# Expert gates of a mixture layer: from a matmul that spreads them over the hidden rows to repeated rows read from memory and a product on GpSimd

## The chip, the cores and the metric

One Trainium2 chip, of which the kernel uses one core. The metric is the time of one execution on the device in microseconds (us). TensorE is called PE below, VectorE DVE, ScalarE ACT, GpSimd POOL and SyncE SP.

## The reference, cut to what matters

A decoder of four layers works on x of 8 x 100 x 256 (T = 800 tokens). Each layer has self-attention, cross-attention and a feed-forward part. In layers 0, 1 and 3 the latter is a mixture of experts, all experts computed for all tokens and weighted by a gate that is zero where the expert was not chosen; layer 2 has a single dense one. For the mixtures (8 experts of 512, 16 of 176, 8 of 176 hidden units):

```python
for e in range(E):
    g = h @ w_gate[e].T
    u = h @ w_up[e].T
    out = jax.nn.silu(g) * u @ w_down[e].T
    y = y + cw[:, e:e + 1].astype(x.dtype) * out
```

## The kernel before, in words

Hidden units stand in partitions. All experts of a layer are laid end to end and cut into tiles of 128 hidden units: 32 tiles in L0_ffn, 22 in L1_ffn, 11 in L3_ffn. The dense L2_ffn has 8 tiles and goes the same way without gates. The 800 tokens are two halves of 400 columns (NT), n = 0 and 1. A half tile has the number t = 2m + n, m being the tile. Float32 values are split into a high and a low float16 part, so each product takes three matmuls for each 128 rows of the inner dimension.

Per half tile PE makes gate(t) (6 matmuls, bank 4 or 7), up(t) (6, bank 5) and "spread" (1, bank 6, L1698): a matmul of `expert_of`, a 0/1 matrix with a scale, by the gates, which writes to each hidden row the gate of that row's expert. Later come 6 matmuls of fall(t), the down product, summed in banks 0 to 3 over all tiles. The order on PE is written out: while fall(t) is made for tile m, gate, up and spread are already made for t + 2, that is tile m + 1. One such step of gate, up, spread, fall is called a half step here, and its columns of work are the same in each. Loops over pairs of tiles run in `over_tiles`; tile 0 and 1 and the last one or two are written out.

On ACT a half tile is the Silu (L1762), and then the cast of the hidden values to float16 (`hid_h`, L1771), which waits for semaphore `hid`. Between them, at n = 0, comes the cast of the next tile's gate and up weights (L1746), and behind the cast, at n = 1, that of the next down weights (L1752). ACT takes them in this order: the Silu of t + 1 stands behind the `hid_h` cast of t.

On DVE a half tile is prod = Silu result x up (L1821), hid = prod x spread gates (L1825), and hid_l = hid - hid_h (L1830); the low parts of the weights follow (L1798, L1803). fall(t) waits for hid_l(t). POOL does nothing in these layers. SP loads the weights of tile m into one of two buffers, a tile or two ahead.

Ahead of the tiles, the router makes logits (L1509), after a wait for the load of `expert_of` (semaphore `extra`); DVE ranks them and makes the gates of `choose`; PE turns them over (L1517), ACT copies them as float16 (`keep_gates`, L1531), and the first spread can go.

Of the kernel before, what the change touches and what calls it, by code (L numbers as in the profile page):

```python
# [19 lines left out]
T = B * S  # L20
P = 128
# [1457 lines left out]
class Router:  # L1479
# [3 lines left out]
    def __init__(self, k, ctx, name, experts, kind, top):  # L1483
        def sb(nm, shape, dt=F32):
            return ctx.enter_context(k.nc.sbuf_tensor(f"{name}_{nm}", shape, dt))

        self.k, self.name, self.E, self.kind, self.top = k, name, experts, kind, top
        E = experts
        self.wr = sb("wr", [P, DC, E])
        self.lower = sb("lower", [S, E, E])  # L1490
        self.score, self.ex = sb("score", [S, B, E]), sb("ex", [S, B, E])
        self.gt, self.eq = sb("gt", [S, B, E, E]), sb("eq", [S, B, E, E])
        self.rank, self.gate = sb("rank", [S, B, E]), sb("gate", [S, B, E])
        self.best, self.total = sb("best", [S, B]), sb("total", [S, B])
        self.high = sb("high", [S, B, E], F16)
        self.parts = sb("parts", [S, B, 2 * E])
        self.s = k.sems("router", ("loaded", "scored", "step", "less", "exped", "split", "turned", "gates"))

    def loads(self, sp):
        a, s = self.k.a, self.s  # L1500
# [12 lines left out]
    def turn(self, pe):  # L1513
        k, E, s = self.k, self.E, self.s
        pe.wait_ge(s["split"], 1)
        for b in range(B):
            ins = pe.transpose(k.banks[0:2 * E, 1 + b // 4, (b % 4) * S:(b % 4 + 1) * S], self.parts[:, b, :],  # L1517
                               k.ident[0:S, 0:S])
        ins.then_inc(s["turned"], 1)
        pe.wait_ge(s["gates"], 1)  # L1520

    def exponentials(self, act):
        s = self.s
# [55 lines left out]
def over_tiles(eng, tiles, tile):  # L1579

    full = (tiles - 1) // 2
    tile(0, 0, True, False)
    tile(0, 1, False, False)
    with eng.Fori(1, full) as i:
        tile(i, 0, False, False)
        tile(i, 1, False, False)
    tile(full, 0, False, tiles % 2 == 1)
    if tiles % 2 == 0:
        tile(full, 1, False, True)


class FeedForward:


    def __init__(self, k, ctx, name, tiles, down, experts=0, scales=False):
# [12 lines left out]
        self.hid_h, self.hid_l = sb("hid_h", [P, 2, NT], F16), sb("hid_l", [P, 2, NT], F16)  # L1608
        self.yT = sb("yT", [P, DC, T])
        if experts:  # L1610
            self.expert_of = sb("expert_of", [P, tiles * P], F16)
        if scales:
            self.sc_g, self.sc_u, self.sc_d = sb("sc_g", [P, tiles]), sb("sc_u", [P, tiles]), sb("sc_d", [P, DC])
        self.s = k.sems("ffn", ("gu0", "gu1", "dn0", "dn1", "extra", "scaled", "src_high", "src_low", "gu_high", "gu_low",
                                "dn_high", "dn_low", "gate", "up", "spread", "silu", "prod", "hid", "hid_high",
                                "hid_low", "down", "out", "turned", "added"))

    def load(self, sp, m, j, again):
        s, a = self.s, self.k.a
# [4 lines left out]
            sp.wait_ge(s["dn_low"], m - 1)  # L1624
        sp.dma_start(self.dn[:, j, :], self.down[m]).then_inc(s[f"dn{j}"], 16)

    def first_loads(self, sp):
        s, a, name = self.s, self.k.a, self.name
        self.load(sp, 0, 0, False)
        if self.experts:  # L1630
            sp.dma_start(self.expert_of[:, :], a[f"{name}_expert_of"]).then_inc(s["extra"], 16)
        if self.scales:
            for dst, nm in ((self.sc_g, "sc_g"), (self.sc_u, "sc_u"), (self.sc_d, "sc_d")):
                sp.dma_start(dst[:, :], a[f"{name}_{nm}"]).then_inc(s["extra"], 16)
        self.load(sp, 1, 1, False)


def feed_forward(f, src, normed_next=True, router=None):
# [7 lines left out]
    with nc.Block() as block:  # L1646
        @block.sync
        def _(sp):
            with sp.Fori(1, tiles // 2) as i:
                f.load(sp, 2 * i, 0, True)  # L1650
                f.load(sp, 2 * i + 1, 1, True)
            if tiles % 2:
                f.load(sp, tiles - 1, 0, True)

        @block.tensor
        def _(pe):
# [12 lines left out]
            def rise(i, j, n, begin):  # L1669

                risen_gate(i, j, n, begin)
                risen_up(i, j, n, begin)

            def risen_gate(i, j, n, begin):

# [10 lines left out]
            def up_alone(i, j, n, begin):  # L1686

                if not begin or n:
                    pe.wait_ge(s["prod"], 2 * (2 * i + j) + n)
                product(5, f.gu_h, f.gu_l, f.src_h, f.src_l,  # L1690
                        [((j, D + c * P), (c, n * NT)) for c in range(DC)], True, True).then_inc(s["up"], 1)

            def spread(i, j, n, begin):
# [8 lines left out]
            def risen_up(i, j, n, begin):  # L1702

                up_alone(i, j, n, begin)
                spread(i, j, n, begin)
# [10 lines left out]
            def tile(i, j, first, last):  # L1716

                for n in range(2):
                    if not last:
                        rise(*((i, 1) if j == 0 else (i + 1, 0)), n, False)  # L1720
# [20 lines left out]
        def _(act):  # L1741
# [12 lines left out]
            def tile(i, j, first, last):  # L1754
# [25 lines left out]
            if scales:  # L1780
                act.wait_ge(s["scaled"], 3)
                for m in range(tiles):
                    tile(m // 2, m % 2, m == 0, m == tiles - 1)
            else:
                over_tiles(act, tiles, tile)
            act.wait_ge(s["down"], 2 * tiles)
# [3 lines left out]
                                   scale=f.sc_d[:, c:c + 1] if scales else OUT_SCALE).then_inc(s["out"], 1)  # L1790
            if normed_next:
                act.preload_act_table(ACT.Sqrt)

        @block.vector
        def _(dve):
# [10 lines left out]
            def tile(i, j, first, last):  # L1806
                m = 2 * i + j
                following = (i, 1) if j == 0 else (i + 1, 0)
                for n in range(2):
                    t = 2 * m + n  # L1810
                    dve.wait_ge(s["silu"], t + 1)
                    dve.wait_ge(s["up"], t + 1)
                    if not first:
                        dve.wait_ge(s["hid_low"], t - 1)
                    if scales:
                        dve.scalar_tensor_tensor(hid[:, n, :], k.banks[:, 5, 0:NT], f.sc_u[:, bass.ds(m, 1)],
                                                 act_g[:, n, :], ALU.mult, ALU.mult).then_inc(s["prod"], 1)
                        dve.wait_ge(s["prod"], t + 1)
                        dve.sem_inc(s["hid"], 1)
                    else:  # L1820
# [486 lines left out]
def program(nc, args, out, first, stages):  # L2307
    k = Core()
    k.nc, k.a, k.kinds, k.used = nc, args, {}, []
    with ExitStack() as ctx:  # L2310
        def sb(nm, shape, dt=F32):
            return ctx.enter_context(nc.sbuf_tensor(nm, shape, dt))
# [38 lines left out]
        def mixture(name, experts, hidden, kind, top):  # L2351
            with ExitStack() as inner:
# [200 lines left out]
```

## Time and profile before

| what | value |
|---|---|
| median of 3 runs | 2617.93 us (2615.62 to 2618.33) |
| the profiled execution, its own time | 2624.93 us |
| span of the profiled execution | 2623.2 us |
| mean granted clock of TensorE | 0.916 of full speed |
| PE / DVE / ACT / POOL busy | 2326.5 / 1811.4 / 1162.7 / 1206.5 us |
| L0_ffn, L1_ffn, L3_ffn, about | 608 to 840, 1447 to 1627, 2522 to 2617 us |

The busy times are sums over all of the program's stages; in the mixture layers POOL stands at zero. Matmuls overlap in the profile: one of 400 columns is shown as 0.33 us long, while the next one starts 0.17 us after it.

### The profile page before, as it was taken

The numbers are of one execution on the slowest core, as the hardware profiler recorded it, in microseconds if no ns is written. First come the engines' busy times: TensorE is split into PE (matmuls) and PEld (weight loads), VectorE is DVE, ScalarE is ACT, GpSimd is POOL, SyncE is SP. The second block draws the span as 40 slices with busy tenths as digits, with TensorE's granted clock in tenths as the row PEclk, the third lists the DMA queues.
The fourth block names the chain that finished last, engine by engine and source line by source line (L and its number), as shares of the span: only waits on it lengthen the run. The fifth ranks groups of instructions, "written<-read, shape, count | busy, mean of one in ns | idle before, by whom it ended". The sixth has DMA issues, their size and how long they took to land. (4 is left out here: it accounts for less than half of the span.)

```text
span 2623.2 us, 43174 instructions
## 1 busy us (share of the span) xinstructions
PE 2326.5 (89%) x15622; PEld 1232.0 (47%) x15622; DVE 1811.4 (69%) x2541; ACT 1162.7 (44%) x2418; POOL 1206.5 (46%) x687
## 2 busy tenths in 40 slices
PE   4987999998998999799999798889799999882888
PEld 3553444454555556244444454456244445441455
DVE  7736777755665867778784665667777775459575
ACT  5454454553443434245454343333245455433353
POOL 1520787881000545287878000655268788124320
PEclk9966999997999989799999798989799999895789
DMA  3030000002221021000000122012000000101011
GB/s 88 1 92 22 1 1 1 1 1 61 63 60 46 1 66 50 1 1 1 1 1 1 59 60 63 12 51 63 8 1 2 1 1 1 45 26 23 16 41 45
DMA packets 70410, 71.03 MB, mean 27 GB/s; under 512 B 34134, under 2 KB 51634, under 8 KB 69782
## 3 DMA queue, kind: packets, MB, share of 16 engines
q1 hardware_dynamic: 70238, 68.73, 9.4%
q8 instruction: 109, 1.79, 0.3%
q14 instruction: 63, 0.52, 0.1%
HBM read 65.86 MB, written 2.69 MB: 26 GB/s over the span
## 5 line engine op out<-in xcount | busy, mean ns | idle before, releaser
L1343 ACT ACTIVATE L_xattn_pr<-banks 128x400 f32<-128x400 f32 x1056 | 475.0, 501 | 551.5 <-PE banks L1255 542.2
L1373 DVE TENSOR_REDUCE L_xattn_top<-banks 128x4 f32<-128x1928 f32 x210 | 443.1, 2110 | 199.7 <-PE banks L1214 199.7
L1202 POOL TENSOR_TENSOR L_xattn_total_w<-L_xattn_total_w,L_xattn_pr 128x800 f32<-128x800 f32 x288 | 542.1, 1882 | 58.7 <-ACT L_xattn_pr L1343 37.9
L1267 PE MATMUL banks<-L_xattn_pr,kv_tok 128*64 128x400 f32 x2112 | 445.3, 501 | 0.4
L1255 PE MATMUL banks<-L_xattn_q_hh,kv_hl 128*64 128x400 f16 x2112 | 362.7, 340 | 2.8 <-ACT L_xattn_pr L1343 2.8
L1255 PE MATMUL banks<-L_xattn_q_l,kv_h 128*64 128x400 f16 x2112 | 357.4, 335 | 0.0
L426 POOL MEMSET L_attn_v<- 100x4096 f32 x3 | 10.5, 3513 | 491.2 <-POOLq L137 491.2
L1255 PEld LDWEIGHTS banks<-L_xattn_q_hh,kv_hl 128*64 128x64 f16 x2112 | 117.5, 108 | 237.2 <-ACT L_xattn_pr L1343 145.6
L1665 PE MATMUL banks<-L_ffn_src_h,L_ffn_gu_h 128*128 128x400 f16 x584 | 198.6, 340 | 3.7 <-DVE L_ffn_src_l L1841 3.4
L1665 PE MATMUL banks<-L_ffn_src_l,L_ffn_gu_h 128*128 128x400 f16 x584 | 198.3, 340 | 0.0
L1214 PE MATMUL banks<-kv_hl,L_xattn_q_hh 64*128 64x482 f16 x498 | 161.2, 409 | 41.8 <-DVE L_xattn_top L1367 20.5
L1665 PE MATMUL banks<-L_ffn_src_h,L_ffn_gu_l 128*128 128x400 f16 x584 | 198.1, 339 | 0.0
L1396 DVE RECIPROCAL banks<-banks 128x100 f32<-128x100 f32 x192 | 138.4, 755 | 76.7 <-PE banks L1280 76.7
L1089 POOL TENSOR_TENSOR L_xattn_q_rot<-L_xattn_prod 96x800 f32<-96x800 f32 x64 | 120.0, 1875 | 114.8 <-DVE L_xattn_prod L1059 114.6
L1267 PEld LDWEIGHTS banks<-L_xattn_pr,kv_tok 128*64 128x64 f32 x2112 | 146.3, 136 | 56.2 <-ACT L_xattn_pr L1343 11.7
L1771 ACT CAST L_ffn_hid_h<-L_ffn_hid 128x400 f16<-128x400 f32 x146 | 76.6, 525 | 214.9 <-DVE L_ffn_hid L1825 196.3
L1199 POOL TENSOR_TENSOR L_xattn_total_w<-L_xattn_pr 128x800 f32<-128x800 f32 x48 | 90.3, 1881 | 171.5 <-ACT L_xattn_pr L1343 171.5
L1189 POOL TENSOR_TENSOR L_xattn_total_w<-L_xattn_total_w,L_xattn_part 128x800 f32<-128x800 f32 x48 | 90.1, 1877 | 153.3 <-DVE L_xattn_part L1414 151.4
L1414 DVE TENSOR_REDUCE L_xattn_part<-L_xattn_pr 128x400 f32<-128x1200 f32 x96 | 140.6, 1485 | 2.2 <-ACT L_xattn_pr L1343 2.2
L715 ACT ACTIVATE L_xattn_q_hh<-banks 64x400 f16<-64x400 f32 x192 | 95.5, 498 | 103.9 <-PE banks L998 90.2
L1214 PE MATMUL banks<-kv_h,L_xattn_q_hh 64*128 64x482 f16 x438 | 141.3, 394 | 0.0
L1255 PEld LDWEIGHTS banks<-L_xattn_q_l,kv_h 128*64 128x64 f16 x2112 | 120.6, 110 | 44.0 <-issue 12.7
(282 smaller groups left out, 4479.1 us busy)
## 6 DMA issues: line engine op xcount, KB each, us to landing
L_ffn_gu<-in_L_ffn_gu SPq DMA_DIRECT2D x73, 256.0 KB, 2.6
L_xattn_raw<-in_L_xattn_raw SPq DMA_DIRECT2D x32, 384.0 KB, 3.0
L_ffn_dn<-in_L_ffn_dn SPq DMA_DIRECT2D x65, 128.0 KB, 2.0
L_xattn_raw<-in_L_xattn_raw SPq DMA_DIRECT2D x16, 288.0 KB, 2.8
L_xattn_rkr<-in_L_xattn_rkr SPq DMA_DIRECT2D x48, 64.0 KB, 3.1
ctx_raw<-in_ctx SPq DMA_DIRECT2D x8, 352.0 KB
L_xattn_kct<-in_L_xattn_kct SPq DMA_DIRECT2D x16, 96.0 KB, 2.8
L_attn_wo<-in_L_attn_wo SPq DMA_DIRECT2D x4, 256.0 KB, 4.5
```

Of the source, the lines that this page charges most:

```text
L715: act.activation(self.k.q_hh[self.at(to, h, n)], self.got(row, bank), ACT.Copy, scale=scale)\
L1089: pool.tensor_tensor(q_rot[:, h % 2, n, :, :], prod[:, n, 0], prod[:, n, 1], ALU.add)\
L1199: pool.tensor_tensor(to, weights_of(LT * v), weights_of(LT * v + t), ALU.add).then_inc(sums, 1)
L1202: pool.tensor_tensor(to, to, weights_of(LT * v + t), ALU.add).then_inc(sums, 1)
L1214: return pe.matmul(k.banks[:, bank, 0:TOP], k.q_hh[rows, b, t * P:(t + 1) * P], keys[rows, at:at + TOP], start=True, stop=True)
L1255: ins = pe.matmul(k.banks[DL * o:DL * (o + 1), c, 0:NT], w, queries(q, b, of_half[o], c), start=n == 0, stop=n == 1)
L1267: ins = pe.matmul(k.banks[DL * c:DL * (c + 1), PV, 0:NT], values, weights[:, c * NT:(c + 1) * NT], start=t == 0, stop=t == LT - 1)
L1343: act.activation(weights_of(u)[0:m, c * NT:(c + 1) * NT], k.banks[0:m, c, 0:NT], ACT.Exp)\
L1373: dve.tensor_reduce(top3[:, 4 * p:4 * p + n], k.banks[:, TOPS:TOPS + n, 0:TOP], X, ALU.max)\
L1396: dve.reciprocal(at, at).then_inc(sem["recip"], 1)
L1414: dve.tensor_reduce(part[:, v % 2, at], pr[:, first:first + len(tiles), at].rearrange("p t n -> p n t"), X, ALU.add).then_inc(sem["parted" ...
L1665: ins = pe.matmul(k.banks[:, bank, 0:NT], w[:, cols[0], cols[1]:cols[1] + P], v[:, at[0], at[1]:at[1] + NT], start=start and p == 0, stop= ...
```

## The change

In tile 2 and all later ones of the three mixture layers the spread matmul is gone. Its place is taken by a buffer `weight` in which each hidden row holds its expert's 800 gates in float32. It is filled from memory: ahead of the tiles PE turns the float32 gates over once more (`turn_whole`, 8 transposes), ACT scales them into `whole` (`keep_whole`, 2 copies of experts x 400), SP stores them to memory (`store_whole`), and then for each tile two DMAs read one row repeated over the partitions (`load_weight`). POOL multiplies the Silu's result by them (`gated`), and DVE makes one product, gated x up, in place of two. The signal `hid` is then an increment of DVE's own, after a wait for its product. The up products alternate between banks 5 and 6. `expert_of` is loaded for two tiles only. Tiles 0 and 1 stay as they were.

```diff
-        self.s = k.sems("router", (... "turned", "gates"))
+        self.whole = sb("whole", [E, T])
+    def turn_whole(self, pe):
+        for b in range(B):
+            ins = pe.transpose(k.banks[0:E, 3 * (b // 4), (b % 4) * S:(b % 4 + 1) * S], self.gate[:, b, :], k.ident[0:S, 0:S])
+        ins.then_inc(s["turned_whole"], 1)
+    def keep_whole(self, act):
+        act.wait_ge(s["turned_whole"], 1)
+        for g in range(2):
+            act.activation(self.whole[:, g * NT:(g + 1) * NT], k.banks[0:E, 3 * g, 0:NT], ACT.Copy, scale=OUT_SCALE)\
+               .then_inc(s["whole"], 1)
+    def store_whole(self, sp):
+        sp.wait_ge(s["whole"], 2)
+        sp.dma_start(self.k.a[f"{self.name}_gates"], self.whole[:, :]).then_inc(s["stored"], 16)
+        sp.wait_ge(s["stored"], 16)
 # FeedForward
-            self.expert_of = sb("expert_of", [P, tiles * P], F16)
+            self.expert_of = sb("expert_of", [P, 2 * P], F16)
+            self.weight = sb("weight", [P, 2, T])
+            self.gated = sb("gated", [P, 2, NT])
+    def load_weight(self, sp, m):
+        ...
+        sp.wait_ge(s["hid"], 2 * m - 2)
+        for rows, of in ((slice(0, cut), e), (slice(cut, P), e if split == P else e + 1)):
+            sp.dma_start(self.weight[rows, m % 2, :], gates[of:of + 1, :].broadcast_to((rows.stop - rows.start, T)))\
+              .then_inc(s[f"weight{m % 2}"], 16)
 # SP
+            if experts:
+                f.load(sp, 2, 0, True)
+                router.store_whole(sp)
+                for m in range(2, tiles):
+                    if m > 2:
+                        f.load(sp, m, m % 2, True)
+                    f.load_weight(sp, m)
 # PE, tile 2 and later
+            def up_apart(i, j, n, first):
+                if first and n:
+                    pe.wait_ge(s["hid"], 4)
+                else:
+                    pe.wait_ge(s["prod"], 2 * (2 * i + j) + n - (0 if first else 1))
+                product(6 if n else 5, ...)
 # PE, ahead of the tiles
             spread(0, 0, 0, True)
+            if experts:
+                router.turn_whole(pe)
 # ACT, tile 0, ahead of the cast of the next weights (L1767)
                         router.keep_gates(act)
+                        router.keep_whole(act)
 # POOL, tile 2 and later
+                    pool.wait_ge(s["silu"], t + 1)
+                    if n == 0:
+                        pool.wait_ge(s[f"weight{j}"], 32 * i)
+                    pool.wait_ge(s["prod"], t - 1)
+                    pool.tensor_tensor(f.gated[:, n, :], act_g[:, n, :], f.weight[:, j, n * NT:(n + 1) * NT], ALU.mult)\
+                        .then_inc(s["gated"], 1)
 # DVE, tile 2 and later
+                        dve.wait_ge(s["gated"], t - 3)
+                        dve.tensor_tensor(hid[:, n, :], f.gated[:, n, :], k.banks[:, 6 if n else 5, 0:NT], ALU.mult)\
+                           .then_inc(s["prod"], 1)
+                        dve.wait_ge(s["prod"], t + 1)
+                        dve.sem_inc(s["hid"], 1)
```

## Rows read from the trace of the kernel before

**Rows 1.** Windows: length, busy us of each engine, granted clock, DMA share, GB/s.

```profile
656.00:721.60 65.60, 65.60 (x390) 37.96 (x388) 44.39 (x82) 29.42 (x62) 0.00 (x0) 1.00 0.22 62
```

**Rows 2.** The chain that ended last, L3_ffn: start, us, what.

```profile
2562.13 3.04 PE banks L1665 x18
2565.35 3.05 PE banks L1665 x18
```

**Rows 3.** Timeline of ACT and DVE in L0_ffn: start us, us, instruction.

```profile
701.23 0.57 DVE L1825 TENSOR_TENSOR L_ffn_hid<-L_ffn_prod,banks 128x400 f32<-128x400 f32 x1
701.83 0.52 ACT L1771 CAST L_ffn_hid_h<-L_ffn_hid 128x400 f16<-128x400 f32 x1 [1.78 <-DVE L_ffn_hid L1825]
702.26 0.41 ACT L1752 ACTIVATE L_ffn_dn_h<-L_ffn_dn 128x256 f16<-128x256 f32 x1
702.84 0.50 ACT L1762 ACTIVATE L_ffn_act_g<-banks 128x400 f32<-128x400 f32 x1 [0.17 <-PE banks L1665]
705.03 0.68 DVE L1798 SCALAR_TENSOR_TENSOR L_ffn_gu_l<-L_ffn_gu,L_ffn_gu_h 128x512 f16<-128x512 f32 x1
705.70 0.58 DVE L1830 TENSOR_TENSOR L_ffn_hid_l<-L_ffn_hid,L_ffn_hid_h 128x400 f16<-128x400 f32 x1
```

**Rows 4.** POOL: a group (busy, mean ns), and one line's durations (min/median/max ns).

```profile
L1202 POOL TENSOR_TENSOR L_xattn_total_w<-L_xattn_total_w,L_xattn_pr 128x800 f32<-128x800 f32 x288 | 542.1, 1882 | 58.7 <-ACT L_xattn_pr L1343 37.9
L2170 POOL TENSOR_TENSOR L_attn_rot<-L_attn_c_part,L_attn_s_part x8: 991/998/1417, 2342.1 to 2362.3; 100x384 f32<-100x384 f32 x8
```

**Rows 5.** Timelines across handovers: ACT to POOL, POOL to PE, DVE to ACT.

```profile
2386.28 1.04 ACT L2120 ACTIVATE L_attn_wave<-L_attn_apart 100x1024 f32<-100x1024 f32 x1
2387.46 3.04 POOL L2176 TENSOR_TENSOR L_attn_apart<-L_attn_ph 100x1024 f32<-100x1024 f32 x1 [1.31 <-ACT L_attn_wave L2120]
...
593.77 5.76 POOL L1202 TENSOR_TENSOR L_xattn_total_w<-L_xattn_total_w,L_xattn_pr 128x800 f32<-128x800 f32 x3
599.59 1.60 PE L1280 MATMUL banks<-L_xattn_total_w,ones 128*64 128x400 f32 x4 [3.25 <-POOL L_xattn_total_w L1202]
...
2284.92 0.63 DVE L1816 SCALAR_TENSOR_TENSOR L_ffn_hid<-banks,L_ffn_sc_u,L_ffn_act_g 128x400 f32<-128x400 f32 x1 [0.79 <-PE banks L1665]
2285.70 0.53 ACT L1771 CAST L_ffn_hid_h<-L_ffn_hid 128x400 f16<-128x400 f32 x1 [0.97 <-PE banks L1665]
```

**Rows 6.** Timeline of L3_attn, DVE and POOL side by side.

```profile
2351.05 0.55 DVE L2205 TENSOR_TENSOR L_attn_c_part<-L_attn_qk,L_attn_cos 100x384 f32<-100x384 f32 x1
2352.00 0.58 POOL L2164 TENSOR_TENSOR L_attn_s_part<-L_attn_qk,L_attn_sin 100x192 f32<-100x192 f32 x1
2354.30 0.95 DVE L2205 TENSOR_TENSOR L_attn_c_part<-L_attn_qk,L_attn_cos 100x384 f32<-100x384 f32 x1
2354.79 0.90 POOL L2164 TENSOR_TENSOR L_attn_s_part<-L_attn_qk,L_attn_sin 100x192 f32<-100x192 f32 x1
```

**Rows 7.** Timelines of PE at the starts of the three mixtures.

```profile
616.77 5.50 PE L1509 MATMUL banks<-L_ffn_wr,xnT 128*100 128x8 f32 x32 [3.96 <-DMA L_ffn_expert_of<-in_L_ffn_expert_of]
1454.68 5.51 PE L1509 MATMUL banks<-L_ffn_wr,xnT 128*100 128x16 f32 x32 [3.01 <-DMA L_ffn_expert_of<-in_L_ffn_expert_of]
2528.07 5.50 PE L1509 MATMUL banks<-L_ffn_wr,xnT 128*100 128x8 f32 x32 [1.36 <-DMA L_ffn_expert_of<-in_L_ffn_expert_of]
```

**Rows 8.** Timeline of L0_ffn from the first gates to tile 1.

```profile
627.35 0.85 PE L1517 MATMUL banks<-ident,L_ffn_parts 100*16 100x100 f32 x8 [0.25 <-DVE L_ffn_parts L1576]
628.25 0.81 ACT L1531 CAST gates<-banks 16x800 f16<-16x800 f32 x1 [3.41 <-PE banks L1517]
628.97 0.62 ACT L1746 ACTIVATE L_ffn_gu_h<-L_ffn_gu 128x512 f16<-128x512 f32 x1
630.79 0.34 PE L1665 MATMUL banks<-L_ffn_src_h,L_ffn_gu_h 128*128 128x400 f16 x1 [0.15 <-DVE L_ffn_gu_l L1798]
```

**Rows 9.** DMA issues: KB each, median us to landing.

```profile
L_ffn_gu<-in_L_ffn_gu SPq DMA_DIRECT2D x73, 256.0 KB, 2.6
L_ffn_expert_of<-in_L_ffn_expert_of SPq DMA_DIRECT2D x1, 1024.0 KB, 7.1
```

More of the change, by code:

```diff
@@ L1496, in __init__ @@
         self.parts = sb("parts", [S, B, 2 * E])
-        self.s = k.sems("router", ("loaded", "scored", "step", "less", "exped", "split", "turned", "gates"))
+        self.whole = sb("whole", [E, T])
+        self.s = k.sems("router", ("loaded", "scored", "step", "less", "exped", "split", "turned", "gates", "turned_whole",
+                                   "whole", "stored"))
     def loads(self, sp):
@@ L1582, in over_tiles @@
     tile(0, 0, True, False)
-    tile(0, 1, False, False)
+    tile(0, 1, False, False, True)
     with eng.Fori(1, full) as i:
@@ L1615, in __init__ @@
                                 "dn_high", "dn_low", "gate", "up", "spread", "silu", "prod", "hid", "hid_high",
-                                "hid_low", "down", "out", "turned", "added"))
+                                "hid_low", "down", "out", "turned", "added", "weight0", "weight1", "gated"))
     def load(self, sp, m, j, again):
@@ L1625, in load @@
         sp.dma_start(self.dn[:, j, :], self.down[m]).then_inc(s[f"dn{j}"], 16)
+    def load_weight(self, sp, m):
+        s, gates = self.s, self.k.a[f"{self.name}_gates"]
+        hidden = self.tiles * P // self.experts
+        e = m * P // hidden
+        split = min((e + 1) * hidden - m * P, P)
+        cut = split if split < P else P // 2
+        sp.wait_ge(s["hid"], 2 * m - 2)
+        for rows, of in ((slice(0, cut), e), (slice(cut, P), e if split == P else e + 1)):
+            sp.dma_start(self.weight[rows, m % 2, :], gates[of:of + 1, :].broadcast_to((rows.stop - rows.start, T)))\
+              .then_inc(s[f"weight{m % 2}"], 16)
     def first_loads(self, sp):
@@ L1630, in first_loads @@
         if self.experts:
-            sp.dma_start(self.expert_of[:, :], a[f"{name}_expert_of"]).then_inc(s["extra"], 16)
+            sp.dma_start(self.expert_of[:, :], a[f"{name}_expert_of"][:, 0:2 * P]).then_inc(s["extra"], 16)
         if self.scales:
@@ L1648, in _ @@
         def _(sp):
[L1649 to L1653, printed above, removed]
+            if experts:
[6 more added lines that the diff above has]
+            else:
+                with sp.Fori(1, tiles // 2) as i:
+                    f.load(sp, 2 * i, 0, True)
+                    f.load(sp, 2 * i + 1, 1, True)
+                if tiles % 2:
+                    f.load(sp, tiles - 1, 0, True)
         @block.tensor
@@ L1667, in product, with rise @@
                 return ins
-            def rise(i, j, n, begin):
-                risen_gate(i, j, n, begin)
-                risen_up(i, j, n, begin)
+            def rise(i, j, n, early):
+                risen_gate(i, j, n, False)
+                if early == 1 or not experts:
+                    risen_up(i, j, n, False)
+                else:
+                    up_apart(i, j, n, early == 2)
             def risen_gate(i, j, n, begin):
@@ L1690, in up_alone @@
                 product(5, f.gu_h, f.gu_l, f.src_h, f.src_l,
+                        [((j, D + c * P), (c, n * NT)) for c in range(DC)], True, True).then_inc(s["up"], 1)
+            def up_apart(i, j, n, first):
+                if first and n:
+                    pe.wait_ge(s["hid"], 4)
+                else:
+                    pe.wait_ge(s["prod"], 2 * (2 * i + j) + n - (0 if first else 1))
+                product(6 if n else 5, f.gu_h, f.gu_l, f.src_h, f.src_l,
                         [((j, D + c * P), (c, n * NT)) for c in range(DC)], True, True).then_inc(s["up"], 1)
@@ L1714, in fall, with tile @@
                 ins.then_inc(s["down"], 1)
-            def tile(i, j, first, last):
+            def tile(i, j, first, last, second=False):
                 for n in range(2):
                     if not last:
-                        rise(*((i, 1) if j == 0 else (i + 1, 0)), n, False)
+                        rise(*((i, 1) if j == 0 else (i + 1, 0)), n, 1 if first else 2 if second else 0)
+                    if first and n == 0 and experts:
+                        pe.wait_ge(router.s["whole"], 2)
                     fall(i, j, n, first, last)
@@ L1752, in high_dn, with tile @@
                 act.activation(f.dn_h[:, j, :], f.dn[:, j, :], ACT.Copy, scale=W_SCALE).then_inc(s["dn_high"], 1)
-            def tile(i, j, first, last):
+            def tile(i, j, first, last, second=False):
                 m = 2 * i + j
@@ L1782, in _ @@
                 for m in range(tiles):
-                    tile(m // 2, m % 2, m == 0, m == tiles - 1)
+                    tile(m // 2, m % 2, m == 0, m == tiles - 1, m == 1)
             else:
@@ L1792, in _, with tile @@
                 act.preload_act_table(ACT.Sqrt)
+        @block.gpsimd
+        def _(pool):
+            def tile(i, j, first, last, second=False):
+                if first or second:
+                    return
+                for n in range(2):
+                    t = 2 * (2 * i + j) + n
+                    pool.wait_ge(s["silu"], t + 1)
[4 more added lines that the diff above has]
+                        .then_inc(s["gated"], 1)
+            if experts:
+                over_tiles(pool, tiles, tile)
         @block.vector
@@ L1804, in low_dn, with tile @@
                    .then_inc(s["dn_low"], 1)
-            def tile(i, j, first, last):
+            def tile(i, j, first, last, second=False):
                 m = 2 * i + j
@@ L1810, in tile @@
                     t = 2 * m + n
-                    dve.wait_ge(s["silu"], t + 1)
+                    early = first or second
+                    if scales or early:
+                        dve.wait_ge(s["silu"], t + 1)
                     dve.wait_ge(s["up"], t + 1)
@@ L1817, in tile @@
                                                  act_g[:, n, :], ALU.mult, ALU.mult).then_inc(s["prod"], 1)
+                        dve.wait_ge(s["prod"], t + 1)
+                        dve.sem_inc(s["hid"], 1)
+                    elif not early:
+                        dve.wait_ge(s["gated"], t - 3)
+                        dve.tensor_tensor(hid[:, n, :], f.gated[:, n, :], k.banks[:, 6 if n else 5, 0:NT], ALU.mult)\
+                           .then_inc(s["prod"], 1)
                         dve.wait_ge(s["prod"], t + 1)
@@ L2361, in mixture @@
                 k.clear("router")
+        for name, experts in (("L0_ffn", 8), ("L1_ffn", 16), ("L3_ffn", 8)):
+            args[f"{name}_gates"] = nc.dram_tensor(f"{name}_gates", (experts, T), F32).ap()
         hadamard_down = nc.dram_tensor("L2_ffn_down", (FFN_TILES, P, D), F32).ap()
```

3 lines of the change are left out of this document (added).

## The prediction

> **What bounds the kernel now.** I read the windows first. In the middle of L0_ffn PE is busy for all of 65.60 us, 390 matmuls at full granted clock [rows 1]; DVE has 44.39 us of work, ACT 29.42, POOL none. So one matmul of 400 columns costs 65.60 / 390 = 0.168 us there, whatever length its record shows. The chain that ended last shows the same pace: a half step begins every 3.22 us and holds 18 matmuls, 3.04 us, with one more, the spread, in the gap [rows 2]. A tile therefore takes 38 x 0.169 = 6.43 us, and without its two spreads 36 x 0.169 = 6.09. As PE never waits, nothing but PE's work counts here now, and the 18% that POOL and the second product of DVE mean are free until they form a chain longer than PE's. The ACT and DVE timelines show how near such a chain is [rows 3]: `hid_h` (cast), then the cast of down weights, then the Silu of the next half tile, each in ACT's order; the Silu ended its wait on PE, that is, it had slack.
>
> **What is removed.** Spreads of tiles 2 and later: 30 + 20 + 9 = 59 tiles, 118 matmuls, 118 x 0.169 = 19.9 us, all of it on the path. If PE stays the bound, that is the gain of the steady part. One DVE product per half tile goes too, 0.57 us, off the path.
>
> **What is added: a chain through ACT, POOL, DVE and ACT.** The Silu of t + 1 stands on ACT behind the `hid_h` cast of t; that waits for hid(t); that now waits for POOL's gated(t), and that for the Silu of t. Everything from Silu to Silu is in series, and its sum is a lower bound of the half tile, though PE needs only 3.04 us. Before, the same circle was 0.50 + 0.57 + 0.57 + 0.43 and handovers, 2.2 us, hidden under PE's 3.21. The terms now:
> - Silu 0.50 [rows 3].
> - ACT to POOL: POOL began 0.14 after ACT's end (2387.32 to 2387.46) [rows 5]. Taken 0.14; bounds 0.04, as an engine's shortest handover (701.80 to 701.83) [rows 3], and 0.22, for two more waits whose value stands in a register.
> - POOL's product of 128x400 from SBUF alone is not in the trace. Nearest are 100x384 at 0.998 us median, 0.991 to 1.417, and 128x800 at 1.882 [rows 4]; the two give 0.0021 us per column, so 400 columns cost 0.998 + 16 x 0.0021 = 1.03. Taken 1.03; bounds 0.99 and 1.42.
> - POOL to DVE: POOL to PE took 0.06 (599.53 to 599.59) [rows 5]. Taken 0.07; bounds 0.03 and 0.15.
> - DVE's product 0.57 [rows 3].
> - DVE to ACT with the wait for its own product and the separate increment of `hid`: L2_ffn has this form, and there the cast began 0.15 after the product's end [rows 5]; a plain handover is 0.03. Taken 0.13; bounds 0.03 and 0.22.
> - From the start of the `hid_h` cast to the start of ACT's next instruction 0.43 [rows 3].
>
> Sum 0.50 + 0.14 + 1.03 + 0.07 + 0.57 + 0.13 + 0.43 = 2.87 per half tile, 5.74 per tile. Once per tile the cast of the down weights stands in the circle: 0.58 to the Silu's start where the Silu had still to wait for PE, so less than that, and 0.32 at the least (0.41 less the 0.09 by which ACT's instructions overlap) [rows 3]; taken 0.42. And once per tile POOL meets DVE at the port. In L3_attn DVE's product of two SBUF inputs takes 0.55 alone and 0.95 while POOL runs, and POOL's 0.58 becomes 0.90 when it begins 0.46 before DVE's end [rows 6]: who comes second waits, POOL for the overlap less about 0.14. Counted from the end of hid(t) at n = 0, DVE begins the low weights at about 0.2, after its own wait and increment, and hid_l 0.67 later, which ends at 1.4; POOL is ready at 0.13 + 0.43 + 0.50 + 0.14 = 1.2. So it loses some 0.09. At n = 1 DVE is done (1.6) as POOL comes (1.6). Circle: 5.74 + 0.42 + 0.09 = 6.25 us per tile. With all low bounds it is 2 x (0.50 + 0.04 + 0.99 + 0.03 + 0.57 + 0.03 + 0.43) + 0.32 = 5.5; with the high ones but POOL's 1.42, 6.9; with that too, 7.6. So it may be under PE's 6.09, or over today's 6.43. I take 6.25, as the middle rows are the nearest in form. PE's slack of about a half step doesn't help, since the last half tile's fall waits for the circle's end in any case. Steady gain: 59 x (6.43 - 6.25) = 10.6 us.
>
> The Trainium skill (GPSIMD Engine Reference, Elementwise — side-by-side cycle accounting) puts a two-input product on GpSimd at about 2.6 cycles an element against DVE's one, which speaks against moving it; 400 columns would be an estimated 0.87 us before dispatch, and the rows' 1.03 stands. Its page SBUF — State Buffer (Who interferes with whom) says that the one of the two that issues second is blocked for the whole of the other's instruction when DVE has two SBUF inputs; the rows of L3_attn agree in kind. If that befell each POOL product in full, the time would be that of the third rival.
>
> **The starts.** In all three mixtures the logits wait for the whole of `expert_of`, after PE idled 3.96, 3.01 and 1.36 us [rows 7]; it is 1 MB in L0_ffn and lands in 7.1 us, where 256 KB take 2.6 [rows 9]. Loaded for two tiles it is 64 KB and lands before x is turned. The change of blocks stays in each idle time, at most the shortest, 1.36; I take 0.75, an estimate between nothing and that: 3.2 + 2.25 + 0.6 = 6.05 us off. Against that, PE's 8 more transposes (0.85, as those of the gates) and ACT's two copies (about 0.5 each, overlapping: 0.95) with handovers stand ahead of ACT's cast of tile 1's weights, which began at 628.97 [rows 8]. It will begin at about 629.3 + 0.85 + 0.1 + 0.9 = 631.1; low parts from 631.8 to 632.45, first matmul of tile 1 at 632.5, not 630.79: 1.7 later, three times 5.1 us. Bounds: 0.9 if the copies are hidden, 2.5 at PE's lower clock. Net 1.0 us off.
>
> **The transfers.** Per tile two DMAs, 410 KB, issue when tile m - 2 is done and are wanted by POOL at the first half of tile m: two half steps and the way to POOL, 2 x 3.1 + 1.2 = 7.4 us later. Nearest rows: 256 KB in 2.6 us, 1 MB in 7.1 behind 384 KB [rows 9], so about 3.5 and at worst 7.1; hidden. SP puts the weights of tile m + 1 behind that wait; they are wanted 6 us later, at 2.6. If it were late, by a us, it would cost 59. The store to memory (2 to 4.5 us) ends about when tile 0 does. The waits of up, on prod or on `hid` 4, are half steps old. The drain at each end is 0.3 longer (POOL's product for one of DVE's, plus the increment), 0.9 in all. L2_ffn is unchanged.
>
> **Sum**, against the profiled execution's own 2624.93: -10.6 - 1.0 + 0.9 = -10.7. The median shown is 7.0 lower for the same kernel, so the change is taken from the median: 2617.9 - 10.7 = 2607.2.
>
> **The rivals.**
> - *PE stays the bound.* If POOL's handovers are 0.04 to 0.08 each and the cast of down weights costs 0.32, the circle is under 6.09 and PE stays full. For it: the shortest rows. Against: three register waits and a chain that must keep to them 118 times. Time: -19.9 - 1.0 + 0.9, 2598.
> - *The circle is about as long as the old tile*, 6.37 to 6.53: the gain is used up, 2613 to 2623. It needs 0.06 to 0.14 more per half tile than I took.
> - *The circle is slower than PE was.* Place: POOL's product between Silu and hid. Price: if it loses a whole instruction of DVE (0.4, as in L3_attn) in one half and 0.2 in the other, the tile is 6.25 + 0.5 = 6.75, +18.9 us, 2637. It decides from 6.43 + 0.1, that is 0.14 more per half tile. For it: 1.417 was seen for 100x384 [rows 4]. Against: the order on DVE leaves POOL's place nearly free, by the times above.
> - *The repeated rows land late.* The one source row is read 128 times, which no row here shows. From 7.4 us on every tile waits, over 2620.
>
> **How the numbers follow.** About what a measurement tells from no change is 0.2%, 5.2 us. Forecast case (circle between 6.12 and 6.36) 0.43; PE the bound 0.22; about equal 0.16; circle slower 0.15; rows late 0.04. The first two are faster, 0.65; the third is the same, 0.16; the last two are slower, 0.19. Time 2607 of the likeliest case, its own range 2601 to 2612. The range goes down to PE's bound with a better start, 2596, and up to a tile of 6.6 us, 2627, and leaves out 0.1 of the slower cases above and little below.
>
> **What the profile of the changed kernel would show.** In the windows of L0_ffn PE under 100%, about 6.09 / 6.25 = 97%, 6.25 us per tile; the waits list with Silu no longer waiting for PE but POOL waiting for ACT, DVE's product for POOL, `hid_h` for DVE; POOL's product at 1.03 mean. The logits 3.2 us sooner after x is turned, tile 1 later by 1.7. PE at 100% there means that the first rival holds; a POOL product with a mean over 1.2 the third; POOL waiting for a DMA the last. The prediction is wrong if the granted clock falls with PE's small waits, or if handovers to and from POOL aren't those of the rows.

## The result, and the profile after

The changed kernel takes 2591.88 us (median of 5 runs, 2590.0 to 2605.34) beside 2615.62 for the kernel before (5 runs, 2613.46 to 2618.33): ratio 0.9914, 95% interval 0.9896 to 0.9932, that is 22.5 us faster, between 18 and 27. The forecast was 2607 in a range of 2596 to 2627, so the time lies 4 us below the range. Of these 4, 2.3 are the starting point: the forecast took its change from 2617.9, where this comparison's median of before is 2615.62. The first rival, that PE stays the bound, is what happened.

Its profiled execution has an own time of 2605.34 and a span of 2603.4 at a mean clock of 0.907; the one of before here has 2624.93, 2623.2 and 0.916. First the windows, with the same columns as [rows 1]: one of the same 65.60 us, one of 100 us in L1_ffn.

```profile
656.00:721.60 65.60, 65.60 (x390) 37.93 (x389) 34.98 (x65) 30.66 (x66) 22.70 (x22) 1.00 0.48 135
1480.00:1580.00 100.00, 100.00 (x594) 57.84 (x592) 53.12 (x99) 46.32 (x100) 34.70 (x33) 1.00 0.44 131
```

PE again starts 390 matmuls in 65.60 us, the rate of before, and a tile now has 36 of them. `hid_h` casts mark the tiles best: from the first, at 655.95, to the 44th, at 786.99, it is 43 half tiles of 3.047, so 6.095 us per tile, not the 6.25 forecast. DVE lost a product per half tile, POOL has 22.7 us of them, and the DMA share went from 0.22 to 0.48. The waits, us in all, times, longest, from 656 to 787 us:

```profile
POOL L_ffn_gated L1866 <- ACT L_ffn_act_g L1822: 85.4, 43, 2.2
ACT L_ffn_hid_h L1832 <- DVEq L1904: 72.0, 44, 1.9
DVE L_ffn_hid L1901 <- POOL L_ffn_gated L1866: 42.6, 43, 1.1
```

This is the list the prediction described: POOL waits for ACT, DVE for POOL, `hid_h` for DVE, and no transfer. It names who waits, not what sets the pace. For that, the instructions of a tile in order of time, from the timelines of ACT, POOL and DVE, one after the other:

```profile
701.74 0.53 ACT L1832 CAST L_ffn_hid_h<-L_ffn_hid 128x400 f16<-128x400 f32 x1 [1.37 <-DVEq L1904]
702.31 0.51 ACT L1822 ACTIVATE L_ffn_act_g<-banks 128x400 f32<-128x400 f32 x1
704.66 0.53 ACT L1832 CAST L_ffn_hid_h<-L_ffn_hid 128x400 f16<-128x400 f32 x1 [1.84 <-DVEq L1904]
705.09 0.41 ACT L1812 ACTIVATE L_ffn_dn_h<-L_ffn_dn 128x256 f16<-128x256 f32 x1
705.43 0.50 ACT L1822 ACTIVATE L_ffn_act_g<-banks 128x400 f32<-128x400 f32 x1
707.90 0.53 ACT L1832 CAST L_ffn_hid_h<-L_ffn_hid 128x400 f16<-128x400 f32 x1 [1.45 <-DVEq L1904]
...
702.89 1.07 POOL L1866 TENSOR_TENSOR L_ffn_gated<-L_ffn_act_g,L_ffn_weight 128x400 f32<-128x400 f32 x1 [1.85 <-ACT L_ffn_act_g L1822]
706.18 1.03 POOL L1866 TENSOR_TENSOR L_ffn_gated<-L_ffn_act_g,L_ffn_weight 128x400 f32<-128x400 f32 x1 [2.22 <-ACT L_ffn_act_g L1822]
...
703.99 0.57 DVE L1901 TENSOR_TENSOR L_ffn_hid<-L_ffn_gated,banks 128x400 f32<-128x400 f32 x1 [0.93 <-POOL L_ffn_gated L1866]
707.24 0.57 DVE L1901 TENSOR_TENSOR L_ffn_hid<-L_ffn_gated,banks 128x400 f32<-128x400 f32 x1 [1.12 <-POOL L_ffn_gated L1866]
```

The circle closes with almost no slack. After the cast at 701.74 the Silu begins 0.57 later, where 0.43 is the least [rows 3]: it still waits a little for PE. After the cast at 704.66 ACT goes on without a gap. The handovers are short: 702.82 to 702.89 from ACT to POOL in one half, 705.93 to 706.18 in the other, 0.03 from POOL to DVE (703.96 to 703.99, 707.21 to 707.24), 0.10 and 0.09 from DVE to ACT (704.56 to 704.66, 707.81 to 707.90). All 118 of POOL's products, minimum, median and maximum in ns:

```profile
L1866 POOL TENSOR_TENSOR L_ffn_gated<-L_ffn_act_g,L_ffn_weight x118: 1028/1040/1134, 633.1 to 2587.5; 128x400 f32<-128x400 f32 x118
```

At the start of a mixture (answering to [rows 7, 8]):

```profile
609.08 5.47 PE L1511 MATMUL banks<-L_ffn_wr,xnT 128*100 128x8 f32 x32 [0.91 <-PEq L137]
619.61 0.85 PE L1519 MATMUL banks<-ident,L_ffn_parts 100*16 100x100 f32 x8
...
620.50 0.81 ACT L1553 CAST gates<-banks 16x800 f16<-16x800 f32 x1 [3.40 <-PE banks L1519]
622.44 0.88 ACT L1535 ACTIVATE L_ffn_whole<-banks 8x400 f32<-8x400 f32 x2 [1.12 <-PE banks L1528]
623.23 0.61 ACT L1806 ACTIVATE L_ffn_gu_h<-L_ffn_gu 128x512 f16<-128x512 f32 x1
...
624.62 0.34 PE L1709 MATMUL banks<-L_ffn_src_h,L_ffn_gu_h 128*128 128x400 f16 x1 [1.03 <-DVE L_ffn_gu_l L1875]
```

The idle time ahead of the logits is 0.91 in all three layers, so 3.05, 2.10 and 0.45 less, 5.6 in all. From the start of the gates' transposes to tile 1's first matmul it is 5.01 where [rows 8] have 3.44, 1.57 more; measured from the end of the transposes the three layers pay 1.6, 1.4 and 2.4, 5.4 in all. About 0.8 of the 2.4 belongs to this one execution. When the eight transposes of L3_ffn came, PE had been idle for 1.19 and 0.91 us with 0.85 of work between, and the granted clock was 0.50, the lower of its two levels (1.2 GHz), from 2523.4 to 2525.3. In the other profiled execution of the same kernel (the first run below) it was 1.00, the higher one (2.4 GHz), after 1.97 and 0.91 us of idle time. The transposes here, and there:

```profile
2523.71 1.54 PE L1528 MATMUL banks<-ident,L_ffn_gate 100*8 100x100 f32 x8
...
2509.25 0.85 PE L1528 MATMUL banks<-ident,L_ffn_gate 100*8 100x100 f32 x8
```

There the three layers pay 1.6, 1.4 and 1.6, 4.6 in all. The transfers (KB each, median us to landing; compare [rows 9]) take longer, with nobody waiting for them:

```profile
L_ffn_gu<-in_L_ffn_gu SPq DMA_DIRECT2D x73, 256.0 KB, 3.7
L_ffn_weight<-L_ffn_gates SPq DMA_DIRECT2D x86, 200.0 KB, 3.5
```

### The profile page after: what moved, and what is told of

Read it like the earlier page. It is cut to its first block and busy times, and to the rows that moved or that the text cites. A ratio compares the mean times of both kernels' runs of the same rounds, so it can differ in the third digit from the quotient of the medians.

```text
span 2603.4 us, 43092 instructions
## 1 busy us (share of the span) xinstructions
PE 2308.9 (89%) x15528; PEld 1222.4 (47%) x15528; DVE 1744.0 (67%) x2423; ACT 1159.4 (45%) x2424; POOL 1333.0 (51%) x805
## 5 line engine op out<-in xcount | busy, mean ns | idle before, releaser
L1866 POOL TENSOR_TENSOR L_ffn_gated<-L_ffn_act_g,L_ffn_weight 128x400 f32<-128x400 f32 x118 | 125.3, 1062 | 356.9 <-ACT L_ffn_act_g L1822 356.9
L1901 DVE TENSOR_TENSOR L_ffn_hid<-L_ffn_gated,banks 128x400 f32<-128x400 f32 x118 | 67.4, 571 | 118.1 <-POOL L_ffn_gated L1866 118.1
```

The lines of the kernel that those rows point to most:

```text
L1866: pool.tensor_tensor(f.gated[:, n, :], act_g[:, n, :], f.weight[:, j, n * NT:(n + 1) * NT], ALU.mult)\
```

## The experiments

Theory: PE is still the bound, because the circle through ACT, POOL and DVE is a little shorter than PE's 6.09 us. Rivals: my sum of 6.25 was right and the gain comes from elsewhere; or the circle is far shorter and never mattered. The runs were made in three jobs, on three chips, each beside the kernel before, which took 2617.14, 2616.70 and 2615.90 us there; ratios below are to that. Differences in us to the changed kernel are to its 2592.39 of the first job, so those of the later jobs also hold what the chips differ by.

### The changed kernel again, and its starts

> The changed kernel as it is, beside its variants on the same chip. Both theories: about 22 us below the kernel before, PE busy for 100% of the middle of L0_ffn, 6.09 us per tile.

2592.39 us, ratio 0.9910 (0.9888 to 0.9932), and 389 matmuls in the 65.60 us. As expected.

One part of the change alone, in the kernel before:

```
-  sp.dma_start(self.expert_of[:, :], a[f"{name}_expert_of"]).then_inc(s["extra"], 16)
+  sp.dma_start(self.expert_of[:, 0:2 * P], a[f"{name}_expert_of"][:, 0:2 * P]).then_inc(s["extra"], 16)
...
+  sp.dma_start(self.expert_of[:, 2 * P:], a[f"{name}_expert_of"][:, 2 * P:]).then_inc(s["rest"], 16)
```

> The kernel before with one part of the change alone: only the first two tiles' columns of expert_of are loaded ahead of the router's logits, the rest right behind the first weights. Spreads stay on PE. In the changed kernel's trace PE's idle time ahead of the logits fell from 3.96, 3.01 and 1.36 us to 0.91 each, 5.6 us in all. If those idle times are the load's alone, this kernel is 5.6 us faster than the one before (about 0.998 of it); if what came out of them is paid back behind the gates (the first weights of the layer wait in the same queue), 0 to 2 us. Of the steady part nothing should change: 6.43 us per tile.

2612.83 us, ratio 0.9978 (0.9968 to 0.9989), 5.8 us faster (2.9 to 8.4). Idle ahead of the logits 0.91 in each layer. The same part undone in the changed kernel:

```
-  self.expert_of = sb("expert_of", [P, 2 * P], F16)
+  self.expert_of = sb("expert_of", [P, tiles * P], F16)
...
-  sp.dma_start(self.expert_of[:, :], a[f"{name}_expert_of"][:, 0:2 * P]).then_inc(s["extra"], 16)
+  sp.dma_start(self.expert_of[:, :], a[f"{name}_expert_of"]).then_inc(s["extra"], 16)
```

> The changed kernel with expert_of loaded in full again ahead of the logits, the one part of the change that has nothing to do with gates or GpSimd. If the load alone made the logits wait, the idle times of 3.96, 3.01 and 1.36 us come back in place of 0.91 each: 5.6 us slower than the changed kernel. The rival, that the whole gain at the logits is spent again behind the gates, expects no difference.

2598.14 us, 5.75 above the changed kernel in the medians, ratio 0.9921 (0.9905 to 0.9938) against 0.9910; the intervals overlap, so this run alone wouldn't settle it. Its timeline does:

```profile
618.37 5.50 PE L1511 MATMUL banks<-L_ffn_wr,xnT 128*100 128x8 f32 x32 [3.94 <-DMA L_ffn_expert_of<-in_L_ffn_expert_of]
```

The idle times are 3.94, 2.88 and 1.20 again. So the rows give the load about 5.5 us, and the medians of the two runs 4.3 and 5.75; neither run shows that any of it is spent again behind the gates.

Then the transposes of all gates ahead of PE's wait for the gates, and ACT's copies behind its cast of tile 1's weights (the lines at their old places, not shown, are gone):

```
   ins.then_inc(s["turned"], 1)
+  self.turn_whole(pe)
   pe.wait_ge(s["gates"], 1)
...
   high_gu(*following, not first)
+  if experts and first and n == 0:
+      router.keep_whole(act)
```

> The changed kernel with the eight transposes of all gates put ahead of PE's wait for the gates, and ACT's two copies of them behind its cast of tile 1's gate and up weights. In the changed kernel from the gates' last transpose to tile 1's first matmul took 3.31, 4.11 and 4.13 us, where the kernel before took 1.73, 2.70 and 1.74: 5.4 us in all. If transposes and copies are what is paid there, this kernel gives back 4 to 5.4 us (about 2587 where the changed kernel takes 2592). If tile 1 waits for something else by then (weights, x), it gives nothing. If the later store and read-back makes tile 2 wait, GpSimd's first product waits for a transfer, and it loses instead.

2587.33 us, ratio 0.9876 (0.9858 to 0.9894), 5.1 us below the changed kernel in the medians (the two intervals, this and 0.9888 to 0.9932, overlap by a little). PE in L0_ffn:

```profile
614.20 0.86 PE L1519 MATMUL banks<-ident,L_ffn_parts 100*16 100x100 f32 x8
614.89 0.85 PE L1529 MATMUL banks<-ident,L_ffn_gate 100*8 100x100 f32 x8
617.64 0.34 PE L1710 MATMUL banks<-L_ffn_src_h,L_ffn_gu_h 128*128 128x400 f16 x1 [0.15 <-DVE L_ffn_gu_l L1875]
```

3.44 us from the gates' transposes to tile 1, as in the kernel before: the eight transposes run ahead of and beside ACT's cast of the gates, for which PE waits anyway. Its median is the lowest so far.

### Laying the circle bare

The circle is the series Silu, POOL's product, DVE's product, `hid_h` cast, next Silu. Here the up product of tiles 2 and later leaves out its low-weight part, so that PE needs less and can no longer hide the circle:

```
-  product(6 if n else 5, f.gu_h, f.gu_l, f.src_h, f.src_l, ...)
+  parts = [(v, c) for c in range(DC) for v in (f.src_h, f.src_l)]
+  for p, (v, c) in enumerate(parts):
+      ins = pe.matmul(k.banks[:, 6 if n else 5, 0:NT], f.gu_h[:, j, D + c * P:D + (c + 1) * P], ...)
```

> Takes PE's cover away to lay the circle through ACT, GpSimd and VectorE bare. The changed kernel, but for tiles 2 and later the up product leaves out its low-weight part (4 matmuls instead of 6 per half tile; this part of the computation is missing). PE then needs 32 x 0.169 = 5.41 us per tile. Theory (the circle is about 6.0 us, just under PE's 6.09): the tile shows 5.9 to 6.1 us in L0_ffn, so nearly nothing is gained although 11% of PE's work is gone: 59 x 0.1 = 6 us or less, PE under 100%. Rival 1 (my forecast's sum, 6.25): it would have shown already, so this kernel would be slower than the changed one. Rival 2 (the circle is far shorter, 5.5 or less): tile at 5.41 to 5.5, 59 x 0.6 = 35 to 40 us faster than the changed kernel.

2596.47 us, ratio 0.9927 (0.9906 to 0.9948), where the changed kernel has 0.9910 (0.9888 to 0.9932): a ninth of the steady part's matmuls gone, and no gain that can be seen. The window, and ACT and POOL over one tile:

```profile
656.00:721.60 65.60, 60.82 (x350) 33.20 (x348) 34.66 (x65) 29.02 (x66) 24.05 (x22) 1.00 0.43 130
```

```profile
705.88 0.53 ACT L1835 CAST L_ffn_hid_h<-L_ffn_hid 128x400 f16<-128x400 f32 x1 [1.96 <-DVEq L1907]
706.31 0.41 ACT L1815 ACTIVATE L_ffn_dn_h<-L_ffn_dn 128x256 f16<-128x256 f32 x1
706.62 0.48 ACT L1825 ACTIVATE L_ffn_act_g<-banks 128x400 f32<-128x400 f32 x1
709.00 0.53 ACT L1835 CAST L_ffn_hid_h<-L_ffn_hid 128x400 f16<-128x400 f32 x1 [1.37 <-DVEq L1907]
709.43 0.50 ACT L1825 ACTIVATE L_ffn_act_g<-banks 128x400 f32<-128x400 f32 x1
711.92 0.53 ACT L1835 CAST L_ffn_hid_h<-L_ffn_hid 128x400 f16<-128x400 f32 x1 [1.99 <-DVEq L1907]
...
707.27 1.04 POOL L1869 TENSOR_TENSOR L_ffn_gated<-L_ffn_act_g,L_ffn_weight 128x400 f32<-128x400 f32 x1 [2.09 <-ACT L_ffn_act_g L1825]
710.00 1.22 POOL L1869 TENSOR_TENSOR L_ffn_gated<-L_ffn_act_g,L_ffn_weight 128x400 f32<-128x400 f32 x1 [1.70 <-ACT L_ffn_act_g L1825]
```

Over 42 half tiles (casts at 657.38 and 784.70) the tile is 6.06 us, with PE needing 5.41. The Silu now follows its cast by 0.43, or by 0.31 behind the cast of down weights: nothing of it waits for PE. So the bare circle is 6.04 to 6.06, 0.03 to 0.05 under PE's 6.09. In this tile it adds up, from cast to cast: 0.43 + 0.31 + 0.48 + 0.17 + 1.04 + 0.03 + 0.57 + 0.09, then 0.43 + 0.50 + 0.07 + 1.22 + 0.03 + 0.57 + 0.10, in all 6.04 (each handover is from one instruction's end to the next one's start; DVE's products begin at 708.34 and 711.25). POOL's product is 0.19 longer in one half than undisturbed; DVE is then in `hid_l`, with two SBUF inputs, from 709.76 to 710.33.

The same with the gated product on DVE (its diff is that of the next section):

> The run with fewer matmuls (the up product of tiles 2 and later leaves out its low-weight part, PE needs 5.41 us per tile), with the gated product on VectorE. There the tile took 6.05, with GpSimd's products of 1.04 and 1.22 and its handovers in the circle. Theory (that circle is what held it): with 0.57 for each product the circle is about 4.8 us, PE is full again, the tile 5.41, 59 x 0.64 = 38 us faster than the run with fewer matmuls, about 2556 us. Rival (something else holds 6.05: transfers at twice the rate, VectorE's or ScalarE's other work): no or little difference, tile over 5.9.

2556.20 us, ratio 0.9781 (0.9754 to 0.9809), tile 5.415 us (casts at 657.30 and 784.56, 47 half tiles), and PE is full again:

```profile
656.00:721.60 65.60, 65.60 (x390) 37.93 (x389) 52.19 (x98) 34.71 (x72) 0.00 (x0) 1.00 0.49 148
```

It is 40 us below the run before it, and 2556 is what the theory asked. The transfers went on (DMA share 0.49), and ACT's and DVE's other work too. What held 6.06 was the way through POOL: its longer product, its handovers and the port that it shares with DVE.

### Lengthening the circle

A further product on POOL ahead of the gated one, its result unused:

```
+  pool.tensor_tensor(f.scrap[:, 0:16], act_g[:, n, 0:16], f.weight[:, j, n * NT:n * NT + 16], ALU.mult)
   pool.tensor_tensor(f.gated[:, n, :], act_g[:, n, :], f.weight[:, j, n * NT:(n + 1) * NT], ALU.mult)
```

> The changed kernel, with one more small product on GpSimd (128x16, result unused) ahead of each gated product. It lengthens the circle by what it takes, an estimate of 0.1 to 0.2 us per half tile, and adds no work to PE. Theory (circle about 6.0, slack of 0.1 per tile or less): tile 6.1 to 6.4 us, 5 to 15 us slower than the changed kernel, PE under 100%. Rival (circle of 5.5): no change, PE stays at 100%.

2613.28 us, ratio 0.9990 (0.9977 to 1.0003): two short extras per tile eat nearly the whole gain. Tile 6.46 (casts at 655.69 and 784.86, 40 half tiles), so 59 x (6.46 - 6.095) = 21.5, and 2613.28 is 20.9 above the changed kernel. POOL, two half tiles:

```profile
701.89 0.40 POOL L1867 TENSOR_TENSOR L_ffn_scrap<-L_ffn_act_g,L_ffn_weight 128x16 f32<-128x16 f32 x1 [1.70 <-ACT L_ffn_act_g L1823]
702.25 1.03 POOL L1868 TENSOR_TENSOR L_ffn_gated<-L_ffn_act_g,L_ffn_weight 128x400 f32<-128x400 f32 x1
705.46 0.22 POOL L1867 TENSOR_TENSOR L_ffn_scrap<-L_ffn_act_g,L_ffn_weight 128x16 f32<-128x16 f32 x1 [2.17 <-ACT L_ffn_act_g L1823]
705.64 1.03 POOL L1868 TENSOR_TENSOR L_ffn_gated<-L_ffn_act_g,L_ffn_weight 128x400 f32<-128x400 f32 x1
```

With 192 columns instead of 16:

> The same with a 128x192 product, an estimate of 0.5 to 0.6 us by the 0.0021 us per column of the rows. It lengthens the circle by 1.0 to 1.2 us per tile. Theory (circle 6.0): tile 7.0 to 7.2, 59 x 1.0 = 55 to 65 us slower than the changed kernel. Rival (circle 5.5): tile 6.5 to 6.7, 25 to 35 us slower.

2662.35 us, ratio 1.0181 (1.0150 to 1.0211), 70 above the changed kernel; tile 7.20 (casts at 655.86 and 785.38, 36 half tiles), 59 x 1.10 = 65. From these two I worked out that the circle without extras was 5.92, well under the 6.05 of the run with fewer matmuls. One extra per tile tells them apart:

```
+  if n == 0:
+      pool.tensor_tensor(f.scrap[:, 0:16], act_g[:, n, 0:16], f.weight[:, j, n * NT:n * NT + 16], ALU.mult)
```

> The changed kernel with the extra 128x16 product on GpSimd in the first half of each tile only. With it in both halves the tile took about 6.47 us for two extras that added 0.18 and 0.36, so the circle without them is 5.92; the large extras give 7.17 - 0.55 - 0.71 = 5.91. One extra of 0.18 makes the circle 6.10, where PE needs 6.09. Theory (circle 5.92): the tile stays at 6.09 to 6.12, 0 to 2 us in all. Rival (the circle is as long as PE's tile already, 6.05 as in the run with fewer matmuls): tile 6.23 to 6.27, 8 to 10 us slower than the changed kernel.

2604.09 us, ratio 0.9957 (0.9941 to 0.9972), about 12 above the changed kernel; tile 6.24 (casts at 655.63 and 786.58, 42 half tiles), 59 x 0.14 = 8.3 by that, the rest within the intervals. The 5.92 was wrong and the rival right. The rows above show the mistake: the extra product is 0.40 in one half and 0.22 in the other, and the gated one behind it 1.03 in both. So in the half with 0.40 the extra had taken over the 0.18 that the gated product otherwise lost to DVE, and subtracting its whole length counted that twice. An extra that meets nothing adds 0.18, from its start to the gated product's (705.46 to 705.64): 6.06 + 0.18 = 6.24 is the tile. With two extras this makes 6.42 where 6.46 was measured; the 0.04 between them stays open. The window of this run is a warning:

```profile
656.00:787.00 131.00, 130.96 (x761) 72.84 (x760) 67.85 (x126) 56.32 (x127) 50.53 (x63) 1.00 0.46 129
```

PE reads as busy all the time although it isn't the bound: 36 x 0.169 = 6.08 of 6.24 us is its work, and the ends of matmuls are modelled. What shows it is the count, 761 in 131 us, or 0.172 us each where [rows 1] have 0.168.

### Which other costs are there

The gated product on DVE, POOL idle (its loop over these tiles is left out, not shown):

```
+  dve.wait_ge(s["prod"], t - 1)
+  dve.tensor_tensor(f.gated[:, n, :], act_g[:, n, :], f.weight[:, j, n * NT:(n + 1) * NT], ALU.mult)\
+      .then_inc(s["gated"], 1)
```

> The changed kernel with the gated product on VectorE (0.57 us) instead of GpSimd (1.03 to 1.06), ahead of VectorE's product into hid; GpSimd idle. Theory (PE is the bound already): no difference from the changed kernel, within 0.1%, tile 6.09. Rival (GpSimd's product holds the pace somewhere): up to 0.9 us per tile faster; or VectorE, now with two products and the low parts, becomes the bound (its busy time per tile is 3.4 + 1.1 us, under 6.09): slower.

2591.38 us, ratio 0.9901 (0.9882 to 0.9921), the changed kernel's own time, 390 matmuls in the 65.60 us. That the product is on POOL rather than on DVE is worth nothing in this kernel, as PE's matmuls set the pace either way; it only takes away the room that the run with fewer matmuls would have needed.

The repeated rows loaded for tiles 2 and 3 only, so that the gates of all later tiles are left out; POOL's wait for the rows (not shown) is set to match:

```
-  f.load_weight(sp, m)
+  if m < 4:
+      f.load_weight(sp, m)
```

> The changed kernel with the repeated rows loaded for tiles 2 and 3 alone; the later tiles multiply by those, so their own gates are left out of the computation. 410 KB per tile less to move. Theory (transfers hidden): same time as the changed kernel, tile 6.09. Rival (the traffic costs something, by late weights or contention): faster by what it costs.

2588.84 us, ratio 0.9895 (0.9869 to 0.9920), 389 to 390 matmuls in the 65.60 us with a DMA share of 0.25 instead of 0.48. The pace of the steady part is the same without the transfers; the 3.5 us between the medians lie inside the intervals.

Moved start and product on DVE together:

> The moved transposes and copies of the earlier run, and the gated product on VectorE. The move alone gave 5 us beside the changed kernel; the product on VectorE alone nothing in the steady part, but at each layer's last tile its chain is shorter by 0.5 to 0.6 us in each half. Expect 2586 us, the same as the moved start alone or 1 to 2 us less. Rival: GpSimd's absence changes the clock or the steady part, more than 3 us either way.

2587.32 us, ratio 0.9892 (0.9866 to 0.9917), the median of the moved start alone (2587.33), which was taken on another chip. The shorter chain at each layer's end isn't seen in it.

## Why the prediction was wrong

- *What bounds the kernel, and what removing 118 spreads is worth while PE bounds it*: right. The tile went from 6.43 to 6.095, 59 x 0.335 = 19.8 us.
- *The circle exists and is the thing to reckon with*: right. It takes over as soon as PE needs less than 6.06.
- *Its length, 6.25 us per tile: the step that failed.* It measured 6.04 to 6.06. The terms, forecast against the bare circle (the run with fewer matmuls), per tile: Silu 1.00 and 0.98; ACT to POOL 0.28 and 0.24; POOL's two products with the port 2.15 and 2.26; POOL to DVE 0.14 and 0.06; DVE's products 1.14 and 1.14; DVE to ACT 0.26 and 0.19; the casts of `hid_h` 0.86 and 0.86; the cast of down weights 0.42 and 0.31. The handovers were 0.19 too long together and the down cast 0.11 too long; the port was 0.11 too short; Silu 0.02. Together -0.21. Each miss is small. But the forecast compared two nearly equal numbers, and 0.21 carried it over the line from 6.04 to above 6.09, where each 0.1 costs 59 x 0.1 = 5.9 us. The down cast could have been read: [rows 3] gave 0.32 for it, and the 0.42 was a middle taken between a row and a wait for PE that the same rows showed.
- *The port*: the place was right, the half in which DVE makes low gate and up weights and then `hid_l`, and so was the rule read from [rows 6], the overlap less 0.14, though the prediction called DVE's 0.55 there "alone". It was not: a POOL product that takes 0.59 undisturbed began 0.02 behind it and took 0.97 (the line below this point). The rule holds for this pair too, 0.53 of overlap and 0.38 lost. In the bare circle `hid_l` ends 1.42 after `hid` (forecast 1.4), but as the handovers are shorter POOL comes at 1.09 instead of 1.2, overlaps by 0.33 and loses 0.19 instead of 0.09. So half of what the handovers saved went to the port. While PE sets the pace, the Silu's wait for PE lets POOL come later, overlap by 0.18 (702.89 to 703.07) and lose 0.04. The Trainium skill (SBUF — State Buffer, Who interferes with whom) says that a DVE instruction with two SBUF inputs contends with a GpSimd one that reads SBUF, that the shared ports are an exclusive lock, and that the order of issue decides who is held. The trace agrees in kind, with 0.19 lost of an overlap of 0.33.

```profile
2351.07 0.97 POOL L2162 TENSOR_TENSOR L_attn_s_part<-L_attn_qk,L_attn_sin 100x192 f32<-100x192 f32 x1
```

- *POOL's product at 1.03*: measured 1.028 to 1.134, median 1.040.
- *The starts*: 6.05 off and 5.1 on forecast; 5.6 off and 5.4 on measured by rows, net -0.2 instead of -1.0. With L3_ffn at the higher clock level, as in the second profiled execution, 4.6 on and net -1.0. Three runs agree with these sizes within their noise.
- *Transfers hidden*: right, no wait for them, and no difference in the windows without them. They landed in 3.5 us as estimated; I had expected none to slow the others, and the gate and up weights went from 2.6 to 3.7.
- *The range*: PE's bound gave 2598, which I gave 0.22, and the range's low end allowed 2 us under it. From tile 1's first matmul to the last down matmul the profiled pair of kernels takes 201.65, 138.29 and 66.65 before and 191.77, 131.77 and 63.88 after, 19.2 less: the 19.8 of the tiles, and 0.6 given back, most likely at the ends, where 0.9 was forecast. With the measured terms the sum is -19.2 with -0.2 to -1.0 of the starts, 2595 to 2596 from the 2615.62 of the comparison; the median found was 2591.88. From PE's idle time ahead of the logits to the last down matmul the three layers together take 470.4 before, and 450.9 and 449.2 in the two profiled executions of the changed kernel, 19.5 and 21.2 less. The profiled pair differs by 19.6, the timed ones by 22.5 (18 to 27) and 23.6 (18 to 29). Whether the 1 to 3 us more are real isn't settled. The two profiled executions of the changed kernel have spans of 2603.4 and 2588.2 us, at mean clocks of 0.907 and 0.920, though both do 36 matmuls in 6.09 in the mixtures: single executions scatter by more than what is open.

## What to carry to other kernels

When work leaves the bounding engine, sum the chain that comes to stand behind it, and compare it with the bound: if the two lie within a few per cent, a sum of so many small handovers can't decide, and the chances should say so. Move an engine's cheap work into a time in which it waits anyway: eight transposes ahead of a wait instead of behind it, with ACT's two copies behind its more urgent cast, were worth about 5 us here, as much as a quarter of the whole steady gain. To find how much slack a hidden chain has, take matmuls away or add a dose to the chain; read the tile from a repeated instruction's start times, and the dose's real cost from the tile, not from its length.

## What the runs showed of the hardware that wasn't expected

- A 128x16 product on GpSimd takes 0.22 us, a 128x192 one 0.59, a 128x400 one 1.03: by these about 0.19, an estimate, does not depend on the columns. The same 128x400 product takes 0.57 on VectorE.
- A product of two SBUF inputs on GpSimd that begins about 0.3 before the end of one of VectorE's is 0.16 to 0.19 longer, 1.19 to 1.22 instead of 1.03, and a short one put first takes that delay instead (0.38 to 0.41 instead of 0.22).
- The engines hand over in 0.03 (GpSimd to VectorE), 0.07 (ScalarE to GpSimd), 0.09 to 0.10 (VectorE to ScalarE with a wait for its own result and a separate increment), and 0.17 to 0.25 from ScalarE to GpSimd in the half tile whose product has one more wait, for the rows of its tile; no run shows whether that wait is the reason.
- PE can read as 99.97% busy over 131 us while it waits for about 2% of it: 761 matmuls at 0.169 are 128.6 us.
